# Turning gathered rows in half-precision parts instead of in f32

## The edit

VectorE now splits a slot's gathered rows, one token per partition, into a high f16 part (a copy with a cast) and a low f16 part (rows less high part). TensorE turns each half of the features by two f16 products with an f16 identity, high part and low part summed in PSUM, where it had one f32 transpose. The split of slot s+2 stands at the end of VectorE's tick of slot s; the splits of slots 0 and 1 and the cast of the identity stand ahead of the first tick. The gather into a buffer now waits for the split that read it, where it waited for the turn.

```diff
+            rows_h, rows_l = (sb(n, [P, 2, D], F16, s5) for n in ("rows_h", "rows_l"))
+            eye_h = sb("eye_h", [P, P], F16, s5)
+            eye_made, rows_hi, rows_split = sem("eye_made"), sem("rows_hi"), sem("rows_split")
...
                     def gather(s, half, par):
                         if exists(s):
                             pool.wait_ge(read_set, s + 1)
-                            wait_from_first(pool, turned, s - 1)
+                            wait_from_first(pool, rows_split, s - 1)
                             wait_from_first(pool, gate_kept, s - 1)
...
                     def turn(s, half, par):
                         if exists(s):
-                            pe.wait_ge(rows_in[par], 16 * half + 16)
+                            pe.wait_ge(rows_split, s + 1)
                             for c in range(KC):
-                                mm = pe.transpose(p_x[:, c * P:(c + 1) * P], rows[:, par, c * P:(c + 1) * P], ident[:])
+                                at = slice(c * P, (c + 1) * P)
+                                pe.matmul(p_x[:, at], rows_h[:, par, at], eye_h[:], start=True, stop=False)
+                                mm = pe.matmul(p_x[:, at], rows_l[:, par, at], eye_h[:], start=False, stop=True)
                             mm.then_inc(turned, 1)
...
+                    pe.wait_ge(eye_made, 1)
                     turn(0, 0, 0)
...
+                    def split_rows(s, half, par):
+                        if exists(s):
+                            dve.wait_ge(rows_in[par], 16 * half + 16)
+                            wait_from_first(dve, turned, s - 1)
+                            V.tensor_copy(rows_h[:, par, :], rows[:, par, 0:D]).then_inc(rows_hi, 1)
+                            dve.wait_ge(rows_hi, s + 1)
+                            V.tensor_tensor(rows_l[:, par, :], rows[:, par, 0:D], rows_h[:, par, :], ALU.subtract
+                                            ).then_inc(rows_split, 1)
...
                         hidden_lo(s, par, 0)
                         weigh(s - 1, half - 1 + par, 1 - par, before)
                         hidden_lo(s, par, 1)
-
+                        split_rows(s + 2, half + 1, par)
+
+                    V.tensor_copy(eye_h[:], ident[:]).then_inc(eye_made, 1)
+                    split_rows(0, 0, 0)
+                    split_rows(1, 0, 1)
                     first = experts_of(ENG.DVE, 0, 1)
                     apply_ln(0, 0, first[0])
                     x_lo(0, 0)
```

## The program it belongs to

```python
x = x + gnn(layernorm(x), W, W_root, bias, edge_index, edge_type_8)
# experts, on xt = layernorm(x), D = 256, H = 1024, E = 8
xn = (xt - mu) * rsqrt(var + LN_EPS)
xe = xn[None] * ln_g[:, None] + ln_b[:, None]
h = gelu(einsum('end,edh->enh', xe, W1) + b1)
y = einsum('enh,ehd->end', h, W2) + b2
out = sum over the two chosen experts of weight * y
x = x + out
```

## The kernel as it stood

| what | value |
|---|---|
| median of 3 runs | 1085.95 us |
| profiled execution: its time, its span | 1088.94 us, 1087.2 us |
| TensorE busy | 839.4 us (77%) |
| VectorE busy | 710.5 us (65%) |
| ScalarE busy | 391.8 us (36%) |
| GpSimd busy | 529.5 us (49%) |
| first and last start of the turns (line 1325) | 741.2 us, 1058.5 us |

### Its profile

The page is one execution under the profiler, slowest core; times in us unless marked ns, Lnnn a source line. Parts: engine busy times, 40 slices in busy tenths (PEclk is TensorE's granted clock), DMA queues, the critical chain, the costliest instruction groups (busy, mean ns, idle before and its releaser), DMA issues. The chain is left out here.

```text
span 1087.2 us, 21248 instructions
## 1 busy us (share of the span) xinstructions
PE 839.4 (77%) x5567; PEld 566.6 (52%) x5567; DVE 710.5 (65%) x1867; ACT 391.8 (36%) x1074; POOL 529.5 (49%) x555
## 2 busy tenths in 40 slices
PE   4799996776677666767666754935999997999994
PEld 1344443554344333444434432924887785887782
DVE  4598765776666666667665656693666664666662
ACT  4133331112112122122210000753776674777662
POOL 1300004777777777777777773001444443444442
PEclk9899998897766778686787686556999998999997
DMA  7544444555545455555553334611332331333331
GB/s 224 179 194 184 184 189 132 145 151 143 156 143 152 146 153 146 151 152 152 147 154 108 107 107 143 222 31 59 52 52 47 51 52 31 51 51 48 50 52 21
DMA packets 71754, 128.14 MB, mean 118 GB/s; under 512 B 14182, under 2 KB 46718, under 8 KB 71518
## 3 DMA queue, kind: packets, MB, share of 16 engines
q0 software_dynamic: 29520, 66.19, 25.3%
q1 hardware_dynamic: 27454, 42.96, 11.2%
q10 hardware_dynamic: 14672, 17.63, 5.1%
HBM read 86.80 MB, written 39.94 MB: 117 GB/s over the span
## 5 line engine op out<-in xcount | busy, mean ns | idle before, releaser
L767 POOL DMA_INDIRECT gathered<-y_table,row_idx x391 | 371.1, 949 | 258.0 <-POOLq L229 139.1
L822 PE MATMUL p_sum<-gathered,hot_w 128*128 x830 | 316.7, 528 | 157.5 <-SPq L758 152.1
L822 PEld LDWEIGHTS p_sum<-gathered,hot_w 128*128 128x128 f32 x830 | 192.7, 256 | 276.1 <-issue 249.5
L846 DVE TENSOR_TENSOR acc<-p_sum,acc 128x256 f32 x415 | 175.8, 424 | 165.1 <-PE p_sum L822 160.2
L1338 PE MATMUL p_h<-xe_h,w1h 128*128 128x128 f16 x896 | 175.8, 221 | 10.7 <-issue 6.8
L1338 PE MATMUL p_h<-xe_l,w1h 128*128 128x128 f16 x896 | 175.8, 221 | 0.0
L1338 PE MATMUL p_h<-xe_h,w1l 128*128 128x128 f16 x896 | 175.7, 221 | 0.0
L1349 PE MATMUL p_y<-w,h_h 128*128 x448 | 172.3, 385 | 2.7 <-DVE h_l L1413 2.7
L1247 POOL DMA_INDIRECT rows<-xn_table,read_now x56 | 55.1, 984 | 230.7 <-DMA out<-y,add_now 103.4
L1299 ACT ACTIVATE h<-p_h,params 128x128 f32<-128x128 f32 x448 | 128.2, 369 | 98.9 <-PE p_h L1338 98.9
L832 DVE TENSOR_SCALAR hot_w<-iota_row,dst_rel,weight 128x128 f32<-128x128 f32 x415 | 152.6, 369 | 2.7 <-PEq L229 2.7
(11 more groups left out here) (236 smaller groups left out, 916.6 us busy)
## 6 DMA issues: line engine op xcount, KB each, us to landing
y_table<-ystage SPq DMA_DIRECT2D x48, 512.0 KB, 2.6
x_first<-in_L_ffn_W ACTq DMA_DIRECT2D x64, 256.0 KB, 3.1
gathered<-y_table,row_idx POOLq DMA_INDIRECT x391, 2.8
out<-acc SPq DMA_DIRECT2D x5, 640.0 KB
xn_table<-xn SPq DMA_DIRECT2D x5, 640.0 KB, 3.4
wg<-in_L_gnn_W SPq DMA_DIRECT2D x8, 256.0 KB, 6.4
x_in<-in_x SPq DMA_DIRECT2D x3, 640.0 KB, 4.5
w1h<-in_x SPq DMA_DIRECT2D x1, 1280.0 KB
```

The source lines that it names most:

```text
L767: pool.indirect_dma_start(out=gathered[:, (t + 1) % RING, :], out_offset=None, in_=y_table[:, :], in_offset=bass.IndirectOffsetOnAxis(ap=r ...
L822: pe.matmul(p_sum[p % SUMS][:, 0:D], hot_w[:, p % HOTS, :], gathered[:, ds(need[p % UNROLL] % RING, 1), :].rearrange("p a d -> p (a d)"), ...
L846: V.tensor_tensor(here, p_sum[p % SUMS][:, 0:D], here, ALU.add).then_inc(added, 1)
```

## On the chip

Slower: a run takes 9.5% more time than it did.

The changed kernel takes 1189.6 us (median of 4 runs, 1189.32 to 1190.69) against 1086.24 us before (4 runs, 1085.07 to 1088.25). The ratio is 1.095, 95% interval 1.0935 to 1.0969: 103.4 us slower. The profiled execution took 1189.7 us and spans 1188.0 us; the one before spans 1087.2 us, so the two traces differ by 100.8 us.

A forecast was written before the change was run, and what follows sets the result against it. The prediction took TensorE to bound the expert stage. To 1086 us it added 108 for 54 late turns and some 3 for the start, 1197, then 3 for the clock: forecast 1200 us, range 1188 to 1240.

The forecast's parts named there:

- TensorE bounds the expert stage: In the 56 expert slots TensorE is busy 145.00 of 145.00 us, so only what delays TensorE counts.
- four f16 products cost TensorE what two f32 turns did: In each slot's turn, four f16 products at 0.055 us take 0.22 us, as the two f32 turns did.
- the wait for h_l carries most of the loss: The turn, formerly at 803.83, now waits for the second h_l's end at 805.01, then a cast and a subtraction.
- nothing is caught up: The next h_l hangs, through ScalarE, on products TensorE issues after the turn, so the tick grows from 5.5 to about 7.5 us.
- each of the turns 2 to 55 is hit: In the expert stage, 54 turns each start 2.0 us late, 108 us in all.
- The delay of a tick: The turn starts at about 805.84 in place of 803.83, 2.0 us late.
- the gap of 0.04 us behind h_l: One of two gaps counted between the second h_l's end and the turn, 0.04 us.
- the waking of TensorE: The gap counted to wake TensorE for the turn, 0.08 us.
- The price of the cast of 256 columns: VectorE's cast in the split, estimated at about 0.25 us from 0.42 us for 512 columns.
- The start: Two casts and a split ahead of the first slot, and a wait for the second gather: some 3 us.
- The clock: TensorE idling 2 us a tick might now and then lower its granted clock, 10 to 40 us more; 3 put in.
- The strongest way to the other side: The h_l the split waits for isn't on the loop, TensorE runs no later, time stays 1086 us; within 0.2% 0.02.

## Afterwards

### Why the prediction was right

The main cause of the 103.4 us is where VectorE's split stands. The turn of a slot now waits for a split that VectorE does behind the second half of h_l, the low part of the hidden values. That half ends only after the time at which TensorE used to turn. So TensorE, which had set the pace at 145.00 busy us of 145.00, stands idle 1.6 to 1.9 us in 52 of the 56 slots, 88.0 us in all, and every time until the low part of the split is done. The gather, whose wait the change moved too, is not what delays the turn: the cast waited for gathered rows once, 4.5 us at the start of the stage.

- That TensorE bounds the expert stage, so that only its delays count: right. With the cast and subtraction on VectorE in the changed kernel's place, but the turn not waiting for them, the kernel took 1087.2 us, the time before (ratio 1.0002, 0.9990 to 1.0013).
- That four f16 products cost TensorE what two f32 turns did, 0.22 us: right to 0.02 us. In the steady ticks of the changed kernel it is 0.23 to 0.24 us from the turn's start to the next product's.
- That the wait for h_l carries most of the loss, and the split's own length the rest: right. The kernel before with nothing new but the turn's wait for that h_l took 1159.3 us, 72.2 us over the 1087.1 us that the kernel before took beside it. The changed kernel lies 30.3 us higher still, 0.55 us a tick (7.48 less 6.93): the turn starts 0.72 us behind h_l's end and not 0.15, because the cast and the subtraction stand between. With the same work moved ahead of the weighing, where it mostly ends before the turn, the time fell to 1096.7 us.
- That nothing is caught up: right. The h_l that the next turn waits for hangs on gelu and so on `up` products behind the delayed turn; after a delay every later tick starts later by it, and the median tick went from 5.56 to 7.48 us.
- That each of the turns 2 to 55 is hit: not quite. Turn 2 came 0.39 us later against the turn ahead of it, because the h_l in question had ended 0.34 us before it already; turn 29 lost nothing, because TensorE pauses for 6.5 us ahead of it and the split was done 6.05 us before it. The 54 ticks lost 100.1 us, not 108: some 3.7 us less for these two, and 52 x 0.08 = 4.2 us less for the next point.
- The delay of a tick, put at 2.0 us: slightly too large, 1.92 us by the median. From h_l's start to the turn the forecast counted 1.52 us, and the trace has 1.41 (1052.95 to 1054.36). The step that was off is the gap of 0.04 us behind h_l: there is none, the cast starts 0.61 us after h_l does, 0.08 us ahead of h_l's listed end. The trace of before had it too, where h_l runs from 804.32 to 805.01 and the instruction behind it is

```profile
804.93 0.15 DVE L1383 COPY gate_now<-rows 128x1 f32 x1
```

  The cast took 0.29 us, not 0.25, and the waking of TensorE 0.06, not 0.08. The Trainium skill, VectorE: DVE Perf Modes, section "The DRAIN you can't avoid", says that a next operation that isn't held starts before the pipeline of the one ahead has emptied; the trace agrees, with these 0.08 us.
- The price of the cast of 256 columns, put at 0.25 us from the 0.42 us of 512 columns: 0.29 measured, against 0.43 for the subtraction of the same shape. The traces have both at both widths: the cast took 0.417 us for 512 columns and 0.286 for 256, the subtraction 0.692 and 0.426. So 256 columns more cost 0.13 and 0.27 us, and by this estimate some 0.16 us of either is there whatever the width. The Trainium skill, the same page, section "The perf-mode tier table", gives a copy of f32 in SBUF twice the rate of a two-operand f32 operation; the trace agrees in what a further column costs, 0.13 against 0.27 us for 256.
- The start, put at 3 us: too large. The first turn came 0.63 us later, and the second split was done before anyone needed it.
- The clock, for which 3 us were put in and up to 40 feared: no loss. The granted clock was 1.00 from 800 to 900 us with 78.30 us busy of 100, and 1.00 from 1000 to 1100 with 76.25; the 0.97 between them was there before the change too, with the pause of TensorE. The stretch of an earlier stage that the fear rested on, 0.50 with 3.88 of 5 us busy from 250 to 255 us, was no guide to it.

The forecast added 114 us, and the two profiled executions differ by 100.8. The terms account for it: 7.9 us too much in the 54 ticks, 2.4 for the start and 3 for the clock, all on the same side. The medians differ by 103.4 us, as the profiled execution before, at 1088.94 us, was slower than its median. So the mechanism held, but 1189.6 us lies only 1.6 us above the lower end of the range, 1188, and a little more of the same error would have left it. The strongest way to the other side was that this h_l isn't on TensorE's loop; the wait alone, which cost 72.2 us, rules it out.

### What to carry to other kernels

In an in-order queue the place of new work matters before its length. Ask when the consumer used to start, and which instruction of that queue is the last ahead of it: here 0.75 us of work a slot cost 0 us where nobody waited, about 10 us in one place and 103 us in another. When the bounding engine waits for an engine that itself waits for the bounding engine's last products, nothing is caught up, and the loss is the delay times the number of turns round the loop. Work that is moved earlier in a queue to free its consumer also moves earlier the time at which its own input must have landed, and where it waits for that input, all that stands behind it in the queue waits too.

### What the runs showed of the hardware

Idle gaps of 1.6 to 1.9 us in each 7.5 us didn't lower TensorE's granted clock: it was 1.00 (2.4 GHz) from 800 to 900 us, with 78.30 of 100 us busy with f16 products, while in the edge stage ahead of this one, which multiplies in f32, it was 0.50 (1.2 GHz) in a stretch of the kernel before with 3.88 of 5 us busy. A busy share like that alone thus doesn't tell what is granted; which property of the two stages makes the difference wasn't tried. The one long pause did lower it. In the changed kernel TensorE idles 6.50 us up to 960.69, and the clock is 0.50 behind that:

```profile
955.00:960.00 5.00, 0.00 (x0) 0.00 (x0) 1.90 (x5) 1.07 (x4) 1.72 (x2) 0.93 0.08 19
960.00:965.00 5.00, 4.31 (x29) 3.12 (x30) 0.88 (x3) 0.00 (x0) 0.86 (x1) 0.50 0.25 34
```

The gather's landing scatters more than its median says. In the changed kernel, and also with the split moved ahead of the weighing, the rows landed 2.7 to 4.3 us after the issue, median 2.8. That spread cost nothing while the split stood late; with the split early the cast waited for the rows ten times from 760 us on, 8.7 us in all. The line of the changed kernel's trace:

```profile
DMA to landing us min/median/max: 2.7/2.8/4.3
```
